# A graph-attention layer on eight cores: fillers on TensorE in the prologue, two products moved, one more block in plain fp32

## The chip, the cores and the metric

One Trainium2 chip, all 8 cores, each with its own 1024 rows of the output and no exchange between them. The metric is the device time of the slowest core in microseconds (us).

## The reference

`x` is 8192 x 256 in fp32, `adj` an 8192 x 8192 matrix of 0 and 1 in int32, `W` is 256 x 256, `a1` and `a2` are vectors.

```python
h = x @ W.T
src = h @ a1
dst = h @ a2
e = jax.nn.leaky_relu(src[:, None] + dst[None, :], negative_slope=0.2)
e = jnp.where(adj == 0, -9e15, e)
attention = jax.nn.softmax(e, axis=1)
out = _layernorm(x + attention @ h, axis=-1)
```

## The kernel before

The exponential of the leaky relu is rewritten as common factors times the larger of a number of the row and a number of the node, so that no core needs an exponential per edge. For one node `j` and all 1024 rows of a core, VectorE makes `w = min(max(row_q, node_q[j]), adj)` in one instruction (L572; the adjacency enters as the number 0 or 1, and the factors are scaled to stay below 1), and the node's other factor `node_v[j]` goes onto `x[j]`. TensorE then accumulates `acc += x_scaled.T @ w` over all nodes; `h` is never made for all nodes, since `W` is applied once at the end.

**Blocks.** The 8192 nodes are 64 blocks of 128. A block's adjacency (128 x 1024 int32, 512 KB) is one DMA into one of 8 slots; the load of block b + 8 is issued when w of block b is made. `x` comes in chunks (`X_ENDS`: 2, 2, 4, 4, 4 blocks, then 8 each), in the same SyncE queue, between the adjacency blocks (`X_AFTER`). The ring of `w` has 4 places (`RING`): w of block b + 4 waits until block b's is used (`wait_w_free`, L315): for a split block until its `w_lo` is made, for a plain one until TensorE has done the block.

**Two ways through TensorE.** A block in `WHOLE` is plain fp32: 4 matmuls of 512 columns with `w` and `x_whole` as they are, in the trace 8 records of L765. Any other block is split: ScalarE copies `w` to the rounded `w_hi` (fp32r, L498), GpSimd subtracts and makes `w_lo` (L417), and likewise `x_hi` (ScalarE, L484) and `x_lo` (GpSimd, L308) for the split blocks of a batch together. TensorE then makes three passes of 4 matmuls: `w_hi x_hi`, `w_hi x_lo`, `w_lo x_hi` (L751). The third pass alone waits for `w_lo`. Every fourth block is plain, and blocks 0 and 1.

**Batches.** Nodes' factors are made for batches: batch 0 is blocks 0 and 1, batch 1 is 2 and 3, batch 2 is 4 to 7, batch 3 is 8 to 11, batch 4 is 12 to 15, batch 5 is 16 to 19, and so on. For each: the elementwise product of `x` with `dst_vec` (L301, `x_dst_product`, in VectorE for `VEC_DST`, in GpSimd for `POOL_DST`), then ScalarE's sums over each row of it (the dots, L455, `DOTS_AT`), the exponentials `node_q` and `node_v` (L460, L461), the scaled `x` (L477, `SCALE_AT`) and `x_hi` (`X_HI_AT`). `x_work` has 3 places for batches.

**The order** is written out by hand: each engine runs over the blocks, and tables say what it does behind which block. GpSimd, behind block b: `w_lo` of b (if split), then `x_lo` of the batch in `X_HI_AT[b]`, then the product of the batch in `POOL_DST_AT[b]`. VectorE: w of b, then the product in `X_DST_AT[b]`, then the row sums (L606) of the blocks in `SUMS_AT[b]`, which lag by 3 blocks at first and catch up at blocks 7 and 8. ScalarE: `w_hi` of b, the scaling, `x_hi`, the dots. All queues are in order.

**The prologue of TensorE** (L831 on): `WARM_UPS` matmuls of 256 columns on a matrix of ones while the weights are loaded, the products of `W_a` with `a1` (L838) and `a2` (L843), and, when `rows_t` has landed, the row products `row_ps` (L744, 4 matmuls of 512 columns, 8 records), from which ScalarE makes the rows' factor (L556) and VectorE the first w (L582). Behind the last block come the sums, the product with `W` and the layer norm.

Of the kernel before, what the change touches and what calls it, by code (L numbers as in the profile page):

```python
# [39 lines left out]
P = 128  # L40
N = 8192
F = 256
# [6 lines left out]
BANK = ROWS // HALVES  # L49
# [7 lines left out]
BATCH_ENDS = [2] + list(range(QUAD, BLOCKS + 1, QUAD))  # L57
BATCHES = len(BATCH_ENDS)
LAST_WHOLE = 55
WHOLE = (0, 1, *range(3, LAST_WHOLE + 1, 4))  # L60
PARTS = tuple(b for b in range(BLOCKS) if b not in WHOLE)
WHOLE_SLOTS = 3
FIRST_STEADY = 7
# [2 lines left out]
def first_block(m):  # L66
    return BATCH_ENDS[m - 1] if m else 0
# [1 line left out]

SUMS_AT = {0: (), 1: (), 2: (), 3: (0,), 4: (1,), 5: (2,), 6: (3,), 7: (4, 5), 8: (6, 7), BLOCKS - 1: (BLOCKS - 2, BLOCKS - 1),  # L70
           **{b: (b - 1,) for b in range(9, BLOCKS - 1)}}
VEC_DST = (0, 2, 4)
X_DST_AT = {2: 2, 6: 4}
POOL_DST_AT = {2: 3, 7: 5, 11: 6}
DOTS_AT = {0: [(1, range(2))], 2: [(2, range(4))], 4: [(3, range(2))], 5: [(3, range(2, 4))],
           7: [(4, range(2))], 8: [(4, range(2, 4))], 9: [(5, range(2))], 11: [(5, range(2, 4))],
           13: [(6, range(2))], 15: [(6, range(2, 4))]}
# [2 lines left out]
for _m in range(FIRST_STEADY, BATCHES):  # L80
    POOL_DST_AT[first_block(_m) - 9] = _m
    DOTS_AT.setdefault(first_block(_m) - 7, []).append((_m, range(2)))
    DOTS_AT.setdefault(first_block(_m) - 5, []).append((_m, range(2, 4)))
    SCALE_AT[first_block(_m) - 4] = _m
    X_HI_AT[first_block(_m) - 2] = _m
WARM_UPS = 3
RING = 4
X_RING = 2 * QUAD
X_SLOTS = 3
POOL_DST = tuple(m for m in range(BATCHES) if m not in VEC_DST)  # L90
TAIL = 1
# [15 lines left out]
def gat_kernel(nc, x_quads, adj, x_rows, x_rows_t, W_a, W_t, out):  # L107
# [3 lines left out]
    with ExitStack() as ctx:  # L111
        def sb(name, shape, dt=F32):
            return ctx.enter_context(nc.sbuf_tensor(name, shape, dt))
# [26 lines left out]
        ones = sb("ones", [P, P])  # L140
# [13 lines left out]
        sum_ps = ctx.enter_context(nc.psum_tensor("sum_ps", [P, ROWS], F32))  # L154

        turned_sums = sum_ps[:, ROWS - 2 * TILES:ROWS].rearrange("p (t c) -> p t c", c=2)
        count = acc[:, 0, 1, 0:2]
# [84 lines left out]
        def batch(m):  # L242

            return range(BATCH_ENDS[m - 1] if m else 0, BATCH_ENDS[m])
# [9 lines left out]
        def parts_of(m):  # L254

            return [b for b in batch(m) if b not in WHOLE]

# [46 lines left out]
        def pool_x_lo(pool, r, m):  # L304

            pool.wait_ge(x_hi_ready, parted_before(r, m + 1))
            wait_x_place(pool, r, m)
            nc.gpsimd.tensor_tensor(x_place(x_lo, m), part_work(m), x_place(x_hi, m).bitcast(F32),  # L308
                                    ALU.subtract).then_inc(x_lo_ready, 1)

        def parts_made(r, b):

            return r * len(PARTS) + sum(n <= b for n in PARTS)

        def wait_w_free(eng, r, b):  # L315

            g = r * BLOCKS + b - RING
            if g < 0:
                return
            if g % BLOCKS in WHOLE:  # L320
                eng.wait_ge(block_done, g + 1)
# [4 lines left out]
        def wait_x_whole_free(eng, r, b):  # L326

            n = r * len(WHOLE) + WHOLE.index(b) - WHOLE_SLOTS
            if n >= 0:
                eng.wait_ge(block_done, n // len(WHOLE) * BLOCKS + WHOLE[n % len(WHOLE)] + 1)  # L330

# [79 lines left out]
        def pool_round(pool, r):  # L411
            for b in range(BLOCKS):
                if b not in WHOLE:
                    pool.wait_ge(hi_ready, parts_made(r, b))
# [4 lines left out]
                if b in X_HI_AT:  # L419
                    pool_x_lo(pool, r, X_HI_AT[b])  # L420
                if r == 0 and b in POOL_DST_AT:
                    x_dst_product(pool, nc.gpsimd, x_dst_pool, POOL_DST_AT[b])

# [23 lines left out]
        def act_dst(act, m, part):  # L447
# [3 lines left out]
            else:  # L451
                act.wait_ge(x_dst_vec, VEC_DST.index(m) + 1)
            for k in part:
# [163 lines left out]
        def vec_round(dve, r, link):  # L617
            for b in range(BLOCKS):
# [4 lines left out]
                else:  # L623
                    vec_weights(dve, b)
                if r == 0 and b in X_DST_AT:
                    x_dst_product(dve, nc.vector, x_dst_vec, X_DST_AT[b])
                for n in SUMS_AT[b]:
# [175 lines left out]
        def pe_round(pe, r):  # L803
# [23 lines left out]
                                 start=True, stop=True).then_inc(worst_counted, 1)  # L827
            pe_products(pe, r, 1)

        @block.tensor  # L830
        def _(pe):  # L831
            pe.wait_ge(constants_ready, 1)
            for _ in range(WARM_UPS):
                nc.tensor.matmul(sum_ps[:, 0:F], ones[:, :], ones[:, 0:1].to_broadcast([P, F]), start=True, stop=True)
            pe.wait_ge(weights_loaded, 16)
            for k in range(FK):
                for o in range(FK):
                    last = nc.tensor.matmul(acc[:, 0, 0, 2 * k:2 * k + 2], w_a[:, o, k * P:(k + 1) * P],  # L838
                                            w_a[:, o, F:F + 1].to_broadcast([P, 2]), start=(o == 0),
                                            stop=(o == FK - 1))  # L840
            last.then_inc(vectors_turned, 1)
            for o in range(FK):
                last = nc.tensor.matmul(acc[:, 1, 0, 0:F], w_a[:, o, F + 1:F + 2].to_broadcast([P, P]), w_a[:, o, 0:F],  # L843
                                        start=(o == 0), stop=(o == FK - 1))
            last.then_inc(vectors_turned, 1)
            pe.wait_ge(src_vec_ready, 1)
            pe_src(pe)
            pe.wait_ge(dst_vec_ready, 1)
            pe_round(pe, 0)
            pe.wait_ge(flag_ready, 1)  # L850
            flag = pe.value_load(unsafe[0:1, 0:1], min_val=0, max_val=1)
            with pe.If(flag > 0):
                wait_product_used(pe, 0, ACT_TILES[-1])
                wait_product_used(pe, 0, VEC_TILES[-1])
                pe_src(pe)
                pe_round(pe, 1)
# [32 lines left out]
```

## Time and profile before

| | |
|---|---|
| median of 3 runs | 224.16 us (223.7 to 224.49) |
| the profiled execution | 224.55 us |
| its spans, cores 0 to 7 | 222.2, 222.5, 221.6, 220.9, 220.0, 221.1, 221.1, 219.0 us |
| busy on core 1 | PE 209.7 us (94%), GpSimd 177.4 (80%), VectorE 172.4 (77%), ScalarE 131.1 (59%) |
| mean granted TensorE clock | 0.978 to 0.993 of 2.4 GHz |

Times in the trace count from the start of a core's span; the time of a run is that of its slowest core and has about 2 us more than the span. PE is TensorE, PEld its weight loads, DVE VectorE, ACT ScalarE, POOL GpSimd, SPq the queue in which SyncE issues DMAs. A row of the timeline gives a start, a length, engine, line, operation, what is written and read, its shape and a count; in brackets stands how long the engine was idle before it and who ended that. An fp32 matmul is two records. Lengths of matmul records overlap, so a stretch of matmuls is measured from start to start. The chain of waits is followed back from the last instruction.

### The profile page before, as it was taken

The numbers are of one execution on the slowest core, as the hardware profiler recorded it, in microseconds if no ns is written. First come the engines' busy times: TensorE is split into PE (matmuls) and PEld (weight loads), VectorE is DVE, ScalarE is ACT, GpSimd is POOL, SyncE is SP. The second block draws the span as 40 slices with busy tenths as digits, with TensorE's granted clock in tenths as the row PEclk, the third lists the DMA queues.
The fourth block names the chain that finished last, engine by engine and source line by source line (L and its number), as shares of the span: only waits on it lengthen the run. The fifth ranks groups of instructions, "written<-read, shape, count | busy, mean of one in ns | idle before, by whom it ended". The sixth has DMA issues, their size and how long they took to land.

```text
span 222.5 us, 2663 instructions; the slowest of 8 cores (219.0 to 222.5 us)
## 1 busy us (share of the span) xinstructions
PE 209.7 (94%) x780; PEld 147.0 (66%) x780; DVE 172.4 (77%) x182; ACT 131.1 (59%) x307; POOL 177.4 (80%) x85
## 2 busy tenths in 40 slices
PE   8699999899999999999999999999999999999950
PEld 6344676464767777676768585858585868888840
DVE  0318999999997969696959796969696978990581
ACT  2225983498667566666666666574845755361360
POOL 0022999769999999999999999999999999980210
PEclk9999999999999999999999999999999999999995
DMA  3899999999999998575856997584756400000023
GB/s 113 247 342 317 348 329 338 339 336 346 266 334 335 336 331 270 149 192 168 195 181 201 269 303 219 158 209 138 224 153 200 149 0 1 3 0 0 0 97 105
DMA packets 14949, 45.86 MB, mean 206 GB/s; under 512 B 1360, under 2 KB 3920, under 8 KB 14928
## 3 DMA queue, kind: packets, MB, share of 16 engines
q1 hardware_dynamic: 14928, 45.62, 66.1%
q8 instruction: 8, 0.13, 0.3%
q14 instruction: 13, 0.11, 0.2%
HBM read 44.57 MB, written 1.05 MB: 205 GB/s over the span
## 4 chain that ended last, share of the span: by engine, by line
PE 75%; POOL 10%; issue 5%; DMA 3%; DVE 2%; ACT 2%; SPq 0%; ACTq 0%; DVEq 0%; POOLq 0%
PE acc L751 51%; PE acc L765 19%; POOL w_lo L417 6%; DMA rows_t<-x_rows_t 3%; PE row_ps L744 3%; POOL x_work L301 2%; POOL x_lo L308 2%; PE sum_ps L799 1%; ACT res L541 1%; PE row_ps L799 1%; PE sum_ps L815 1%; DVE res L651 0%; DVE bn L679 0%; ACT row_ps L556 0%; DVE res L642 0%
## 5 line engine op out<-in xcount | busy, mean ns | idle before, releaser
L417 POOL TENSOR_TENSOR w_lo<-w,w_hi 128x1024 fp32r<-128x1024 f32 x48 | 115.0, 2432 | 5.2 <-ACT w_hi L498 5.0
L572 DVE SCALAR_TENSOR_TENSOR w<-row_ps,node_q,adj_sb 128x1024 f32<-128x1024 f32 x63 | 80.6, 1280 | 21.8 <-PE acc L765 16.9
L606 DVE SCALAR_TENSOR_TENSOR sum_ps<-w,node_v,sum_ps 128x1024 f32<-128x1024 f32 x63 | 80.6, 1280 | 0.3
L498 ACT CAST w_hi<-w 128x1024 fp32r<-128x1024 f32 x48 | 50.2, 1045 | 45.1 <-DVE w L572 45.1
L751 PE MATMUL acc<-w_hi,x_hi 128*128 128x512 f32 x192 | 57.6, 421 | 0.9 <-ACT w_hi L498 0.9
L765 PE MATMUL acc<-w,x_whole 128*128 128x512 f32 x128 | 57.5, 593 | 0.0
L751 PE MATMUL acc<-w_lo,x_hi 128*128 128x512 f32 x192 | 52.1, 392 | 1.0 <-POOL w_lo L417 0.9
L751 PE MATMUL acc<-w_hi,x_lo 128*128 128x512 f32 x192 | 51.5, 389 | 0.0
L751 PEld LDWEIGHTS acc<-w_hi,x_hi 128*128 128x128 f32 x192 | 35.8, 188 | 15.2 <-issue 9.0
L301 POOL TENSOR_TENSOR x_work<-x_sb,dst_vec 128x1024 f32<-128x1024 f32 (+1 forms) x14 | 32.7, 2333 | 13.5 <-DMA x_sb<-x_quads 13.5
L751 PEld LDWEIGHTS acc<-w_lo,x_hi 128*128 128x128 f32 x192 | 35.6, 188 | 10.2 <-POOL w_lo L417 3.0
L751 PEld LDWEIGHTS acc<-w_hi,x_lo 128*128 128x128 f32 x192 | 36.0, 188 | 7.6
L765 PEld LDWEIGHTS acc<-w,x_whole 128*128 128x128 f32 x128 | 24.1, 189 | 25.5 <-issue 23.2
L455 ACT ACTIVATE x_work<-x_work 128x256 f32<-128x256 f32 x64 | 26.1, 409 | 14.0 <-POOL x_work L301 10.9
L308 POOL TENSOR_TENSOR x_lo<-x_work,x_hi 128x768 fp32r<-128x768 f32 (+2 forms) x16 | 29.9, 1867 | 5.3 <-ACT x_hi L484 5.2
L477 ACT ACTIVATE x_work<-x_sb,node_v 128x256 f32<-128x256 f32 x47 | 20.5, 500 | 0.0
L484 ACT CAST x_hi<-x_work 128x768 fp32r<-128x768 f32 (+2 forms) x16 | 13.3, 833 | 5.4 <-PE acc L765 4.0
L455 ACT ACTIVATION_READ_ACCUMULATOR x_work<-x_work 128x1 f32 x64 | 12.0, 188 | 0.0
L428 POOL TENSOR_TENSOR res<-res,divided 128x256 f32<-128x256 f32 x3 | 2.2, 727 | 11.8 <-ACT divided L535 11.8
L744 PE MATMUL row_ps<-rows_t,src_vec 128*128 128x512 f32 x8 | 6.6, 999 | 2.0 <-DMA rows_t<-x_rows_t 2.0
L477 ACT ACTIVATE x_whole<-x_sb,node_v 128x256 f32<-128x256 f32 x13 | 6.5, 497 | 0.0
L744 PEld LDWEIGHTS row_ps<-rows_t,src_vec 128*128 128x128 f32 x8 | 2.5, 330 | 5.8 <-issue 5.8
(55 smaller groups left out, 73.5 us busy)
## 6 DMA issues: line engine op xcount, KB each, us to landing
adj_sb<-adj SPq DMA_DIRECT2D x63, 512.0 KB, 9.5
x_sb<-x_quads SPq DMA_DIRECT2D x6, 1024.0 KB, 14.0
x_sb<-x_quads SPq DMA_DIRECT2D x3, 512.0 KB, 15.4
rows_t<-x_rows_t SPq DMA_DIRECT2D x2, 512.0 KB, 7.9
res<-x_rows SPq DMA_DIRECT2D x1, 1024.0 KB, 11.0
out<-res SPq DMA_DIRECT2D x4, 256.0 KB, 2.8
x_sb<-x_quads SPq DMA_DIRECT2D x2, 256.0 KB, 6.4
adj_sb<-adj SPq DMA_DIRECT2D x2, 256.0 KB, 9.5
```

Of the source, the lines that this page charges most:

```text
L301: ops.tensor_tensor(work(m), x_blocks(m), dst_vec[:, :].unsqueeze(1).broadcast_to([P, len(batch(m)), F]), ALU.mult).then_inc(made, 1)
L308: nc.gpsimd.tensor_tensor(x_place(x_lo, m), part_work(m), x_place(x_hi, m).bitcast(F32), ALU.subtract).then_inc(x_lo_ready, 1)
L417: nc.gpsimd.tensor_tensor(w_lo[:, b % RING, :], w[:, b % RING, :], w_hi[:, b % RING, :].bitcast(F32), ALU.subtract).then_inc(lo_ready, 1)
L455: last = nc.scalar.activation(work(m)[:, k, :], work(m)[:, k, :], ACT.Copy, accum_out=dst[:, b:b + 1])
L477: last = nc.scalar.activation(to, x_sb[:, b, :], ACT.Copy, scale=node_v[:, b:b + 1])
L484: nc.scalar.copy(x_place(x_hi, m), part_work(m)).then_inc(x_hi_ready, 1)
L498: nc.scalar.copy(w_hi[:, b % RING, :], w[:, b % RING, :]).then_inc(hi_ready, 1)
L572: nc.vector.scalar_tensor_tensor(w[:, b % RING, :], row_ps[:, :], node_q[:, b:b + 1], adj_block(b).bitcast(U32), ALU.max, ALU.min).then_in ...
L606: made = nc.vector.scalar_tensor_tensor(sum_ps[:, :], w[:, b % RING, :], v, sum_ps[:, :], ALU.mult, ALU.add)
L744: last = nc.tensor.matmul(row_ps[:, at], src_vec[:, k, 0:1].to_broadcast([P, P]), rows_t[:, k, at], start=(k == 0), stop=(k == FK - 1))
L751: last = nc.tensor.matmul(acc[:, h, f, :], x_part[:, b % X_RING, f * P:(f + 1) * P], w_part[:, b % RING, h * BANK:(h + 1) * BANK], start=F ...
L765: last = nc.tensor.matmul(acc[:, h, f, :], x_whole[:, WHOLE.index(b) % WHOLE_SLOTS, f * P:(f + 1) * P], w[:, b % RING, h * BANK:(h + 1) * ...
```

## The change

Block 6 becomes a plain block, so it has no `w_hi` and no `w_lo`, and batch 2's `x_hi` and `x_lo` cover blocks 4 and 5 alone. Batch 4's product leaves VectorE (behind w of block 6) for GpSimd (behind block 5). Batch 5's product, on GpSimd, goes from behind block 7 to behind block 8. In TensorE's prologue there are four warm-ups of 256 columns instead of three, and two fillers of 512 columns between the products of `W_a` and the row products. The fillers write to `sum_ps`, which block 0's sum overwrites.

```diff
-WHOLE = (0, 1, *range(3, LAST_WHOLE + 1, 4))
+WHOLE = (0, 1, 3, 6, *range(7, LAST_WHOLE + 1, 4))
...
-VEC_DST = (0, 2, 4)
-X_DST_AT = {2: 2, 6: 4}
-POOL_DST_AT = {2: 3, 7: 5, 11: 6}
+VEC_DST = (0, 2)
+X_DST_AT = {2: 2}
+POOL_DST_AT = {2: 3, 5: 4, 8: 5, 11: 6}
...
-WARM_UPS = 3
+WARM_UPS = 4
+FILLED = 2
...
+        def pe_warm(count, n):
+
+            for _ in range(count):
+                nc.tensor.matmul(sum_ps[:, 0:n], ones[:, :], ones[:, 0:1].to_broadcast([P, n]), start=True, stop=True)
+
         @block.tensor
         def _(pe):
             pe.wait_ge(constants_ready, 1)
-            for _ in range(WARM_UPS):
-                nc.tensor.matmul(sum_ps[:, 0:F], ones[:, :], ones[:, 0:1].to_broadcast([P, F]), start=True, stop=True)
+            pe_warm(WARM_UPS, F)
...
             last.then_inc(vectors_turned, 1)
+            pe_warm(FILLED, BANK)
             pe.wait_ge(src_vec_ready, 1)
             pe_src(pe)
```

## Rows read from the trace of the kernel before

**Rows 1.** The page's chain that ended last, by engine, core 1

```profile
PE 75%; POOL 10%; issue 5%; DMA 3%; DVE 2%; ACT 2%; SPq 0%; ACTq 0%; DVEq 0%; POOLq 0%
```

**Rows 2.** The chain of waits in order of time: start, length, what, count

```profile
21.67 2.38 POOL w_lo L417
...
51.29 1.20 PE acc L751 x4
...
64.45 3.43 PE acc L765 x8
67.89 8.17 PE acc L751 x36
```

**Rows 3.** Timeline of TensorE's matmuls, core 1, blocks 7 and 8

```profile
37.51 3.59 PE L765 MATMUL acc<-w,x_whole 128*128 128x512 f32 x8
41.75 1.17 PE L751 MATMUL acc<-w_hi,x_hi 128*128 128x512 f32 x4 [0.65 <-ACT w_hi L498]
```

**Rows 4.** Timeline of GpSimd, core 1, 18 to 66 us

```profile
19.84 0.73 POOL L308 TENSOR_TENSOR x_lo<-x_work,x_hi 128x256 fp32r<-128x256 f32 x1 [4.65 <-ACT x_hi L484]
...
28.29 8.11 POOL L417 TENSOR_TENSOR w_lo<-w,w_hi 128x1024 fp32r<-128x1024 f32 x3
...
38.15 2.36 POOL L301 TENSOR_TENSOR x_work<-x_sb,dst_vec 128x1024 f32<-128x1024 f32 x1
41.69 2.40 POOL L417 TENSOR_TENSOR w_lo<-w,w_hi 128x1024 fp32r<-128x1024 f32 x1 [1.17 <-ACT w_hi L498]
...
51.19 1.84 POOL L308 TENSOR_TENSOR x_lo<-x_work,x_hi 128x768 fp32r<-128x768 f32 x1
52.99 2.37 POOL L301 TENSOR_TENSOR x_work<-x_sb,dst_vec 128x1024 f32<-128x1024 f32 x1
55.31 7.14 POOL L417 TENSOR_TENSOR w_lo<-w,w_hi 128x1024 fp32r<-128x1024 f32 x3
```

**Rows 5.** Timeline of VectorE, core 1, 18 to 66 us

```profile
20.43 1.22 DVE L301 TENSOR_TENSOR x_work<-x_sb,dst_vec 128x1024 f32<-128x1024 f32 x1
22.04 1.28 DVE L572 SCALAR_TENSOR_TENSOR w<-row_ps,node_q,adj_sb 128x1024 f32<-128x1024 f32 x1 [0.40 <-DMA adj_sb<-adj]
...
31.09 3.05 DVE L301 TENSOR_TENSOR x_work<-x_sb,dst_vec 128x1024 f32<-128x1024 f32 x1
34.06 1.27 DVE L606 SCALAR_TENSOR_TENSOR sum_ps<-w,node_v,sum_ps 128x1024 f32<-128x1024 f32 x1
35.47 1.29 DVE L572 SCALAR_TENSOR_TENSOR w<-row_ps,node_q,adj_sb 128x1024 f32<-128x1024 f32 x1
...
39.25 1.28 DVE L572 SCALAR_TENSOR_TENSOR w<-row_ps,node_q,adj_sb 128x1024 f32<-128x1024 f32 x1
```

**Rows 6.** Block 7's adjacency load in SyncE's queue, core 1: issue, time to landing

```profile
L349 SPq DMA_DIRECT2D adj_sb<-adj x1: 586/586/586, 11.1 to 11.1; - x1
...
DMA to landing us min/median/max: 19.4/19.4/19.4
```

**Rows 7.** The same of block 9's adjacency load, core 1

```profile
L349 SPq DMA_DIRECT2D adj_sb<-adj x1: 432/432/432, 18.8 to 18.8; - x1
...
DMA to landing us min/median/max: 18.7/18.7/18.7
```

**Rows 8.** Timeline of TensorE's matmuls in the prologue, core 1

```profile
5.40 2.05 PE L843 MATMUL acc<-w_a 128*128 128x256 f32 x4
9.46 6.58 PE L744 MATMUL row_ps<-rows_t,src_vec 128*128 128x512 f32 x8 [2.01 <-DMA rows_t<-x_rows_t]
```

**Rows 9.** The same of core 2, the row products

```profile
9.95 5.29 PE L744 MATMUL row_ps<-rows_t,src_vec 128*128 128x512 f32 x8 [2.33 <-DMA rows_t<-x_rows_t]
```

**Rows 10.** Core 0, slice 14 to 15: length, engines' busy time, granted clock, DMA share, GB/s

```profile
14.00:15.00 1.00, 1.00 (x3) 0.40 (x2) 0.75 (x1) 0.00 (x0) 0.87 (x1) 0.71 1.04 315
```

**Rows 11.** Load of batch 2's x in SyncE's queue, core 1: issue, time to landing

```profile
L357 SPq DMA_DIRECT2D x_sb<-x_quads x1: 438/438/438, 6.6 to 6.6; - x1
...
DMA to landing us min/median/max: 12.7/12.7/12.7
```

## The prediction, made before the changed kernel ran

> **What bounds the kernel now.** I read the page's chain first. It gives TensorE 75% of the span and GpSimd 10% [rows 1], so TensorE's work is most of the time and not all of it. In order of time the chain tells where the rest lies: from 21.67 us it runs almost only over GpSimd (its first long piece stands there), at 51.29 it passes to TensorE, and from 64.45 it alternates 3.43 us (a plain fp32 block) and 8.17 us (three split blocks, 2.72 each) without a hole [rows 2]. From 64.45 on nothing but TensorE's own work counts; whatever the change gains or loses is read at that point, the start of block 15. Between the end of the row products (9.46 + 6.58 = 16.04, below) and 64.45 TensorE has five plain blocks (0, 1, 3, 7, 11) and ten split ones, 17.15 + 27.2 = 44.4 us of work in 48.4 us. So 4.0 us are waits. One of them stands before block 8: TensorE idles 0.65 us for w_hi [rows 3].
>
> The chain names GpSimd, but one must ask what GpSimd waits for. Its w_lo of block 8 starts at 41.69 although it was free at 40.51 (38.15 + 2.36) [rows 4]. It waits for ScalarE's w_hi, and that for VectorE's w of block 8, at 39.25 [rows 5]. VectorE's rows from 22.04 to 43 lie end to end. So **VectorE bounds blocks 3 to 9**. Its queue holds one thing that is far too dear: batch 4's product at 31.09 takes 3.05 us, where the same shape took 1.22 us at 20.43 [rows 5]. At 31.09 GpSimd is inside its w_lo of block 5 (the second of the three that start at 28.29 [rows 4]); the product ends 1.1 us after that w_lo does. The three w_lo together take 8.11 us, against 7.14 for three undisturbed ones at 55.31 (2.36 from start to start, the last 2.40 long) [rows 4], so GpSimd's next one lost 1.0 us as well. The Trainium skill, page "SBUF — State Buffer", section "Who interferes with whom", gives the reason: a VectorE instruction with two SBUF inputs shares a port pair with GpSimd, and whichever starts first keeps it for its whole instruction. By that, the trace agrees, in both directions; the w and sum instructions, with PSUM operands, stay at 1.28 beside busy GpSimd.
>
> **The change part by part.** All times are of core 1, the slowest.
>
> Batch 4's product leaves VectorE. Before, the sum behind w(6) began at 34.06; now it begins at 31.09, 2.97 us sooner, and so do w(7) (35.47 to 32.50) and w(8) (39.25 to 36.28) [rows 5], if nothing else holds them. Block 7's adjacency landed at 30.5 (11.1 + 19.4) and block 9's at 37.5 (18.8 + 18.7) [rows 6, 7]; w(9) now comes near 40.1. Both are in time, by 2.0 and 2.5 us. w_lo(8) follows w(8) by 2.44 (41.69 less 39.25), so it starts at 38.72.
>
> The product's new place, GpSimd behind block 5. Take GpSimd's queue as before up to 28.29, the cautious end. w_lo(4) and w_lo(5) at 2.36 each end at 33.0, the product (2.32 from start to start [rows 4]) at 35.3. Block 6's w_lo is gone. x_lo of batch 3 (1.80) ends at 37.1, before 38.72. ScalarE's dots of batch 4 behind block 7 find their product in time. Cost: nothing, the cover being 1.6 us of idle GpSimd; without it each us would push w_lo(8) by one.
>
> Block 6 plain. TensorE pays 3.43 instead of 2.72, +0.71. GpSimd saves a w_lo, ScalarE a w_hi, and batch 2's x_lo shrinks from 768 columns to 512; between 0.73 for 256 and 1.84 for 768 [rows 4] that is 1.3, 0.5 saved. What hides the 0.71 is block 9's wait for its w_lo, which ends at 45.8 (below). If the head gains nothing, block 6 begins at 34.8 (37.51 less 2.72 [rows 3]), blocks 6, 7 and 8 end at 38.2, 41.7 and 44.4, and block 9's first two passes at 46.2: 0.4 us show. A head earlier by 0.4 us or more hides all. Bounds: 0 and +0.71 (no cover at all); I take 0, since I expect 1.3 us from the head.
>
> Batch 5's product behind block 8 instead of 7. It stood at 38.15, in idle time; now it stands between w_lo(8) and w_lo(9), both on the path. GpSimd then has no hole: w_lo(8) 38.72, product 41.08, w_lo(9) 43.40, w_lo(10) 45.8, x_lo 48.2, product 50.0, w_lo(12) 52.3, w_lo(13) 54.7, w_lo(14) 57.0 (steps 2.36, 2.32, 1.80 [rows 4]). ScalarE's dots of batch 5 behind block 9 need this product at 43.4 and stand ahead of w_hi(10); that puts w_hi(10) at about 44.8 and costs w_lo(10) 0.1, included. TensorE: block 10's third pass starts at 48.2, done 49.2 (a third of 2.72); block 11 to 52.6; block 12 waits for w_lo(12) to 54.7, done 55.6; blocks 13 and 14 end at 61.1, with their w_lo ready before. So block 15 starts at about 61.15 instead of 64.45: **3.3 us**. Of the 2.97 from VectorE none is lost, because w_lo(9) and w_lo(10) also stop waiting for w_hi, which pays for the product between them.
>
> The head. TensorE was free at 7.45 (9.46 less 2.01 idle) and then made the eight records of the row products in 6.58 us [rows 8]; at 2.4 GHz eight such records take 3.43 [rows 2], so nearly all of them ran at 1.2 GHz, though the clock column of core 1 says 1.00 in the head. Core 2 needed 5.29 [rows 9], so there it rose some 3.3 us after they began, on core 1 some 5.9 us; core 0's record shows the grant itself between its levels, 0.71, in the slice from 14 to 15 us [rows 10]. New: one warm-up more (two records of half the columns, 0.86 at 1.2 GHz), so free at 8.3; two fillers (four records) take 3.43 at 1.2 GHz or 1.72 at 2.4. Bounds for the end of the row products, 16.04 now: all slow, 8.3 + 3.43 + 6.86 = 18.6; all fast, 9.46 + 3.43 = 12.9. With a rise 3.3 to 5.9 us after the second group of w_a products begins (5.40 before [rows 8], 6.3 now), at 9.6 to 12.2, half the remaining slow time is saved: (18.6 + 9.6)/2 = 14.1 to 15.4. I take 14.7, the rows being nearest to that: 1.3 us earlier. But it **buys nothing at the end**: w(3) waits at 22.04 for block 3's adjacency (0.40 of idle [rows 5]), the queue is at its rate there, and everything after it on VectorE hangs on that. It only gives block 6 its cover on TensorE.
>
> Sum, against the profiled execution (224.55 us, span 222.5): 0 for the head, −3.3 for the four placements together: 221.25. That execution is 0.39 above the median 224.16, so I forecast 220.9 to 221.25, and write 221.0.
>
> **Rivals.** (a) *The port again, at batch 2's product.* It stays on VectorE. Now it starts at 20.43 and w_lo(2) at 21.67, just clear of each other. With the head 1.3 us earlier w(2) ends at about 18.9 and w_lo(2) could start at 20.0; the product must wait for its x, which landed at 19.3 (6.6 + 12.7 [rows 11]). VectorE wins by 0.7 us. Is x later by that, GpSimd goes first, the product ends near 20.0 + 2.38 + 1.1 = 23.5, and w(3) starts at 23.4 instead of 22.04: the gain falls by 1.3, to 222.3. For it: landings differ by more than that between cores. Against: it must happen on one of the latest cores. The rule on the port pair, as above, is what would decide. 0.17.
>
> (b) *The clock stays low through the row products.* End at 18.6, 2.5 later; w(3) had 0.4 of slack, so VectorE's queue moves by about 2.1, and TensorE's own sum is 18.6 + 45.1 = 63.7. Gain 0.8 to 1.2: 223.1. For it: core 1 was busy from 1.08 to 7.45 without getting 2.4 GHz. 0.07.
>
> (c) *Slower: the fillers hold the array and do not raise the clock.* The place is as in (b), but the rise comes only during blocks 0 and 1. TensorE's sum is then 63.7 plus half of what the rise is later than 18.6, so it passes 64.45 + 0.7 from a rise at 21.5; at 22.5 block 15 starts at 65.7 and the time is 225.4. For it: the fillers multiply ones, and matmuls of ones had not raised it on core 1. Against: on every core the row products did within 6 us, and they still run. 0.04.
>
> (d) *More.* TensorE unhindered from 14.7 would reach block 15 at 14.7 + 45.1 = 59.8, gain 4.6: 219.5. It needs adjacency 3 and batch 3's x early on all cores. 0.07.
>
> (e) *The placements cancel.* If w(8) is held where it was (a landing late by over 5 us, or a wait I do not see), the product between w_lo(8) and w_lo(9) makes block 15 start at 41.69 + 22.4 = 64.1: no change. 0.05.
>
> **Numbers.** Forecast 0.60, own range 220.4 to 221.8. Reaching to (d) below and (a) above gives 219.7 to 222.9. About 0.3% (0.7 us) is what a measurement can tell from no change; (b) is mostly faster by that. Faster 0.90, same 0.06, slower 0.04.
>
> **What would show it.** In the changed profile: no VectorE product at block 6, w(7) near 32.5 and w(8) near 36.3; GpSimd without a hole from w_lo(8) on; TensorE's last wait at block 12; block 15 at about 61.2; w(3) still waiting for a transfer although the row products end before 15.5. It is wrong if w(8) starts after 38, if a product near 20 us takes over 1.3 us on the slowest core, or if TensorE waits after 61.

## The result, and the profile after

The changed kernel takes 221.66 us (median of 4 runs, 221.54 to 222.75) against 224.28 us (median of 4, 223.7 to 224.49): a ratio of 0.9896, 95% interval 0.9873 to 0.9920, so 2.6 us less. The profiled execution is one of 221.66 us; its spans are 217.5, 218.2, 219.7, 219.8, 219.2, 217.6, 219.1 and 218.0 us on cores 0 to 7. The forecast was 221.0 us, in 219.7 to 222.9. The ratios and intervals here, though not the medians, leave out executions in a slower state (over 1.5% above the fastest of the same kernel, or one die longer at a lower clock); they are one of 223.82 us in e8, 223.89 in e9, 224.83 in e11, and 229.88 and 245.79 in e5.

Two words are used throughout: the head is TensorE's prologue up to the end of the row products, and the placements are the rest of the change, block 6 in plain fp32 and the new places of the two products.

**The chain of the slowest core.** The page's chain by engine, core 3:

```profile
PE 90%; DMA 4%; DVE 1%; ACT 1%; SPq 0%; issue 0%; ACTq 0%; DVEq 0%
```

GpSimd had 10% of it before [rows 1] and has left it on this core. The chain of waits in order of time (start, length, what, count) says what stands there instead:

```profile
1.74 8.63 DMA rows_t<-x_rows_t
...
10.50 5.37 PE row_ps L745 x8
15.87 7.03 PE acc L766 x16
...
41.38 8.44 PE acc L752 x36
...
61.45 3.43 PE acc L766 x8
```

Six plain blocks and nine split ones are 6 × 3.43 + 9 × 2.72 = 45.1 us of work, and from 15.87 to 61.45 TensorE takes 45.6 for them. Of 4.0 us of waits half a microsecond is left, half of that in the group of 8.44, where three split blocks should take 8.17. Block 15 starts at 61.45 instead of 64.45 [rows 2]. The rest of the span is 158.35 us, and was 158.05; in the kernels below it lies between 157.9 and 158.8, so it follows no part of the change.

The chain gives all of this to TensorE, but one piece in it was a wait. The timeline of the same core at block 9 (PEld is the weight load, which had been idle for 0.37 us):

```profile
44.86 1.07 PE L752 MATMUL acc<-w_hi,x_lo 128*128 128x512 f32 x4
45.88 0.76 PEld L752 LDWEIGHTS acc<-w_lo,x_hi 128*128 128x128 f32 x4 [0.37 <-POOL w_lo L418]
```

A pass takes 0.91 us from start to start, so TensorE was through with two passes of block 9 at 45.77, and began the third only at 45.88, when w_lo(9) was there.

**A second slow core has another chain.** Core 2 has a span of 219.7 us, 0.1 less. Its chain of waits, same columns:

```profile
43.44 2.41 POOL w_lo L418
45.90 3.96 PE acc L752 x16
...
61.49 3.43 PE acc L766 x8
```

and its timeline of TensorE over blocks 9 and 10:

```profile
45.90 1.21 PE L752 MATMUL acc<-w_lo,x_hi 128*128 128x512 f32 x4 [0.77 <-POOL w_lo L418]
46.94 1.09 PE L752 MATMUL acc<-w_hi,x_hi 128*128 128x512 f32 x4
...
48.79 1.07 PE L752 MATMUL acc<-w_lo,x_hi 128*128 128x512 f32 x4
49.70 3.59 PE L766 MATMUL acc<-w,x_whole 128*128 128x512 f32 x8
```

Here TensorE came in time, and waited 0.77 us for w_lo(9), which stood behind batch 5's product. Behind block 9 it waits no more: w_lo(10) was ready at 48.3 (43.44 plus two of 2.42), but TensorE's own two passes of block 10 ran to 48.79. So two limits lie close together at block 9: TensorE's own work behind a late head (two passes done at 45.77 on core 3), and w_lo(9), which the queues of VectorE and GpSimd deliver (45.88 and 45.90 on cores 3 and 2; 45.66 and 45.69 on cores 4 and 6). On all four the second is the later one. It goes back to VectorE's w(4), which waited for block 4's adjacency, here on cores 3 and 2:

```profile
24.65 1.28 DVE L573 SCALAR_TENSOR_TENSOR w<-row_ps,node_q,adj_sb 128x1024 f32<-128x1024 f32 x1 [0.33 <-DMA adj_sb<-adj]
24.68 1.28 DVE L573 SCALAR_TENSOR_TENSOR w<-row_ps,node_q,adj_sb 128x1024 f32<-128x1024 f32 x1 [0.90 <-DMA adj_sb<-adj]
```

Seven cores waited for this load (by 0.33 to 1.24 us), and on these seven block 15 starts 36.6 to 36.7 us behind w(4), although block 0 starts anywhere from 13.1 to 15.7. Core 5 alone did not wait; there TensorE's own work, 45.2 us from block 0 on, decides.

**VectorE and GpSimd.** VectorE's timeline, core 3 (two sums, of 2.67 us together, follow w(7) without a gap):

```profile
21.84 1.28 DVE L573 SCALAR_TENSOR_TENSOR w<-row_ps,node_q,adj_sb 128x1024 f32<-128x1024 f32 x1 [0.38 <-DMA adj_sb<-adj]
...
32.50 1.28 DVE L573 SCALAR_TENSOR_TENSOR w<-row_ps,node_q,adj_sb 128x1024 f32<-128x1024 f32 x1
33.70 2.67 DVE L607 SCALAR_TENSOR_TENSOR sum_ps<-w,node_v,sum_ps 128x1024 f32<-128x1024 f32 x2
36.28 1.28 DVE L573 SCALAR_TENSOR_TENSOR w<-row_ps,node_q,adj_sb 128x1024 f32<-128x1024 f32 x1
```

w(7) and w(8) start at 32.50 and 36.28, where they started at 35.47 and 39.25 [rows 5]. w(3) still waits for its adjacency on this core, and w(4) for the next one. GpSimd's timeline, the same core:

```profile
32.15 2.45 POOL L302 TENSOR_TENSOR x_work<-x_sb,dst_vec 128x1024 f32<-128x1024 f32 x1
34.52 1.86 POOL L309 TENSOR_TENSOR x_lo<-x_work,x_hi 128x768 fp32r<-128x768 f32 x1
38.72 2.36 POOL L418 TENSOR_TENSOR w_lo<-w,w_hi 128x1024 fp32r<-128x1024 f32 x1 [2.34 <-ACT w_hi L499]
41.03 2.42 POOL L302 TENSOR_TENSOR x_work<-x_sb,dst_vec 128x1024 f32<-128x1024 f32 x1
43.40 4.86 POOL L418 TENSOR_TENSOR w_lo<-w,w_hi 128x1024 fp32r<-128x1024 f32 x2
```

Batch 4's product, behind block 5, is followed by x_lo and then by 2.34 us of idle: it costs nothing. The three w_lo that took 8.11 us around VectorE's product [rows 4] are two at 27.43 in 4.79 us. From 38.72 GpSimd has no hole.

### The profile page after: what moved, and what is told of

It reads as the page before. It is cut to its first block, busy times and chain, and to the rows that moved or that the text cites. A ratio compares the mean times of both kernels' runs of the same rounds, so it can differ in the third digit from the quotient of the medians.

```text
span 219.8 us, 2663 instructions; the slowest of 8 cores (217.5 to 219.8 us)
## 1 busy us (share of the span) xinstructions
PE 208.6 (95%) x782; PEld 146.8 (67%) x782; DVE 169.4 (77%) x181; ACT 129.7 (59%) x306; POOL 175.9 (80%) x85
## 4 chain that ended last, share of the span: by engine, by line
PE 90%; DMA 4%; DVE 1%; ACT 1%; SPq 0%; issue 0%; ACTq 0%; DVEq 0%
PE acc L752 58%; PE acc L766 27%; DMA rows_t<-x_rows_t 4%; PE row_ps L745 2%; PE sum_ps L800 1%; ACT res L542 1%; PE row_ps L800 1%; PE sum_ps L816 1%; DVE res L652 0%; DVE bn L680 0%; DVE res L643 0%; ACT divided L536 0%; SPq L373 0%; SPq L358 0%; DVE std L637 0%
## 5 line engine op out<-in xcount | busy, mean ns | idle before, releaser
L418 POOL TENSOR_TENSOR w_lo<-w,w_hi 128x1024 fp32r<-128x1024 f32 x47 | 111.3, 2390 | 3.9 <-ACT w_hi L499 3.8
L573 DVE SCALAR_TENSOR_TENSOR w<-row_ps,node_q,adj_sb 128x1024 f32<-128x1024 f32 x63 | 80.6, 1279 | 22.0 <-PE acc L766 16.9
L499 ACT CAST w_hi<-w 128x1024 fp32r<-128x1024 f32 x47 | 49.1, 1044 | 41.6 <-DVE w L573 41.6
L766 PE MATMUL acc<-w,x_whole 128*128 128x512 f32 x136 | 60.9, 593 | 0.0
L752 PE MATMUL acc<-w_lo,x_hi 128*128 128x512 f32 x188 | 50.6, 390 | 0.0
L302 POOL TENSOR_TENSOR x_work<-x_sb,dst_vec 128x1024 f32<-128x1024 f32 (+1 forms) x15 | 34.9, 2324 | 14.8 <-DMA x_sb<-x_quads 14.8
L766 PEld LDWEIGHTS acc<-w,x_whole 128*128 128x128 f32 x136 | 25.7, 189 | 27.2 <-issue 25.0
L309 POOL TENSOR_TENSOR x_lo<-x_work,x_hi 128x768 fp32r<-128x768 f32 (+3 forms) x16 | 29.0, 1813 | 3.7 <-ACT x_hi L485 3.7
L485 ACT CAST x_hi<-x_work 128x768 fp32r<-128x768 f32 (+3 forms) x16 | 13.1, 818 | 5.3 <-PE acc L766 4.0
L745 PE MATMUL row_ps<-rows_t,src_vec 128*128 128x512 f32 x8 | 5.4, 836 | 2.1 <-DMA rows_t<-x_rows_t 2.1
L834 PE MATMUL sum_ps<-ones 128*128 128x256 f32 (+1 forms) x12 | 5.7, 633 | 1.1 <-DVE log_top L698 1.1
## 6 DMA issues: line engine op xcount, KB each, us to landing
x_sb<-x_quads SPq DMA_DIRECT2D x6, 1024.0 KB, 15.9
```

Source lines behind the costliest of these rows:

```text
L302: ops.tensor_tensor(work(m), x_blocks(m), dst_vec[:, :].unsqueeze(1).broadcast_to([P, len(batch(m)), F]), ALU.mult).then_inc(made, 1)
L418: nc.gpsimd.tensor_tensor(w_lo[:, b % RING, :], w[:, b % RING, :], w_hi[:, b % RING, :].bitcast(F32), ALU.subtract).then_inc(lo_ready, 1)
L485: nc.scalar.copy(x_place(x_hi, m), part_work(m)).then_inc(x_hi_ready, 1)
L499: nc.scalar.copy(w_hi[:, b % RING, :], w[:, b % RING, :]).then_inc(hi_ready, 1)
L573: nc.vector.scalar_tensor_tensor(w[:, b % RING, :], row_ps[:, :], node_q[:, b:b + 1], adj_block(b).bitcast(U32), ALU.max, ALU.min).then_in ...
L745: last = nc.tensor.matmul(row_ps[:, at], src_vec[:, k, 0:1].to_broadcast([P, P]), rows_t[:, k, at], start=(k == 0), stop=(k == FK - 1))
```

## The experiments

Eleven kernels, one of them run twice. "Block 15" is the start of TensorE's record of it, which is some 0.15 us ahead of the chain's number; the latest core's is given unless a core is named. Before has 64.30, after 61.33.

### Each part alone, and the whole without one

**e1, the head alone** (the kernel after, placements undone):

```diff
-WHOLE = (0, 1, 3, 6, *range(7, LAST_WHOLE + 1, 4))
-VEC_DST = (0, 2)
-X_DST_AT = {2: 2}
-POOL_DST_AT = {2: 3, 5: 4, 8: 5, 11: 6}
+WHOLE = (0, 1, *range(3, LAST_WHOLE + 1, 4))
+VEC_DST = (0, 2, 4)
+X_DST_AT = {2: 2, 6: 4}
+POOL_DST_AT = {2: 3, 7: 5, 11: 6}
```

> The warm-up and the two fillers alone, every placement as in the kernel before. Theory (VectorE's queue from w(3) on, released by a transfer, sets block 15): row products end at about 14.5 on most cores instead of 14.8 to 16.0, w(3) still waits for its adjacency, block 15 starts where it did; ratio 0.998 to 1.001. Rival A (the earlier start passes through to the end): 1.0 to 1.5 us less, ratio 0.993 to 0.996.

223.74 us, ratio 0.9980 (0.9965 to 0.9995): 0.4 us. Block 0 starts at 13.0 to 14.6 instead of 14.6 to 15.9, and block 15 at up to 63.17 instead of 64.30. The page's chain of its slowest core, 2, by engine:

```profile
PE 79%; POOL 10%; issue 5%; DVE 2%; ACT 2%; DVEq 0%; ACTq 0%; POOLq 0%
```

GpSimd keeps its 10%. On the five cores where block 0 starts at 14.3 or later, block 15 comes 48.2 to 48.4 us behind it, as on six cores of the kernel before, where block 0 starts anywhere from 14.6 to 15.9. So a head was passed on in the kernel before, and not stopped by w(3)'s transfer. Its core 0 shows how, beside core 1 in [rows 4] and [rows 5]; GpSimd's three w_lo and VectorE's product:

```profile
27.90 8.12 POOL L417 TENSOR_TENSOR w_lo<-w,w_hi 128x1024 fp32r<-128x1024 f32 x3
31.07 2.67 DVE L301 TENSOR_TENSOR x_work<-x_sb,dst_vec 128x1024 f32<-128x1024 f32 x1
```

On both cores the product starts at 31.1, but it ends at 33.74 here and at 34.14 on core 1. That is 5.84 and 5.85 us behind the start of w_lo(4), since it is w_lo(5) that it has to wait for. GpSimd runs without a gap from w_lo(2) to there, and w_lo(2) follows w(2), which follows the row products. So the path went from the head over GpSimd's queue into the end of the product, and VectorE's own wait at w(3) was not on it.

On the other three cores of e1, where block 0 starts at 13.0 to 14.0, the distance is 48.9 to 49.2 us; there VectorE waited for adjacency as early as w(1), 0.53 to 0.80 us. On the profiled execution block 15 is 1.1 us sooner, as rival A has it; the medians differ by 0.4 us, as the theory has it. One execution of each kernel is profiled (before 0.4 us above its median, e1 0.35 below), so the two are not reconciled.

**e2, no head** (the kernel after, with the prologue of before):

```diff
-WARM_UPS = 4
-FILLED = 2
+WARM_UPS = 3
+FILLED = 0
```

> The changed kernel with three warm-ups and no filler. Theory: the gain of the whole change stays but for at most 0.5 us (block 6 loses part of its cover on TensorE): ratio 0.990 to 0.992. Rival A: only half of the gain is left, ratio 0.994 to 0.996.

222.04 us, ratio 0.9912 (0.9885 to 0.9939). The chain of waits of its slowest core, 6:

```profile
10.35 6.74 PE row_ps L745 x8
17.08 7.02 PE acc L766 x16
...
62.40 3.43 PE acc L766 x8
```

It runs over TensorE alone, 45.3 us from 17.08 to 62.40. The times of e2 and the kernel after can't be told apart, but the trace shows another limit. On cores 1, 4, 5 and 6, where block 0 starts at 15.6 to 16.9, block 15 comes 45.3 us behind it: with the placements in, TensorE's own work passes a late head on to the end, in 3.1 us less than the 48.4 before. Block 15 is at 62.24 on core 6, 0.9 us later than in the kernel after. Together e1 and e2 give 0.998 × 0.9912 = 0.9892, the 0.9896 of the whole change.

**e3, batch 4's product alone** (the kernel before, changed so):

```diff
-VEC_DST = (0, 2, 4)
-X_DST_AT = {2: 2, 6: 4}
-POOL_DST_AT = {2: 3, 7: 5, 11: 6}
+VEC_DST = (0, 2)
+X_DST_AT = {2: 2}
+POOL_DST_AT = {2: 3, 5: 4, 7: 5, 11: 6}
```

> Batch 4's product from VectorE to GpSimd behind block 5, and nothing else. Theory: w(8) starts near 36.3 on the slowest core, but GpSimd has w_lo(4), w_lo(5), the product, w_lo(6), x_lo, batch 5's product (2.36 x 3 + 2.32 x 2 + 1.80) in line from 28.3, so w_lo(8) starts at about 41.8 as before; from there it runs without a hole, TensorE's waits at blocks 8 to 10 shrink, block 15 at 62.2 instead of 64.3: 1.5 to 2.2 us less, ratio 0.990 to 0.9935. Rival B (GpSimd bounds, VectorE does not): no gain or 1 us more, ratio 1.000 to 1.004.

223.15 us, ratio 0.9966 (0.9946 to 0.9987). GpSimd's timeline, slowest core (0):

```profile
28.33 4.80 POOL L417 TENSOR_TENSOR w_lo<-w,w_hi 128x1024 fp32r<-128x1024 f32 x2
...
39.61 2.36 POOL L301 TENSOR_TENSOR x_work<-x_sb,dst_vec 128x1024 f32<-128x1024 f32 x1
41.93 7.12 POOL L417 TENSOR_TENSOR w_lo<-w,w_hi 128x1024 fp32r<-128x1024 f32 x3
```

w_lo(8) starts at 41.93, where it started at 41.69 before [rows 4]: w(8), at 36.07 on this core and 34.7 to 36.1 over all, comes 3 us sooner than the 39.25 of core 1 before, and GpSimd, now in line from 28 us on, is not free to use it. The gain (block 15 at 62.75 at the latest) is from w_lo(9) and w_lo(10), which follow without waits. So the schedule is the theory's. The profiled execution, 222.83 us, is 1.7 us below that of the kernel before and in its range; the median, 1.0 us below, and the ratio stay short of it. The interval excludes no gain at all. For w_lo(8) itself to come sooner, GpSimd has to be relieved of block 6's w_lo as well: e4 below, which differs from e3 in block 6 and the head, has it at 37.0 to 38.3.

**e5, block 6 alone** (the kernel before, changed so):

```diff
-WHOLE = (0, 1, *range(3, LAST_WHOLE + 1, 4))
+WHOLE = (0, 1, 3, 6, *range(7, LAST_WHOLE + 1, 4))
```

> The kernel before with block 6 in plain fp32 and nothing else: batch 4's product stays on VectorE. Theory: VectorE's product still starts inside GpSimd's w_lo(5), takes near 3 us, and w(8) stays at 38 to 39.3; TensorE's 0.71 us more falls into its wait before block 8. Ratio 0.998 to 1.002. Rival D (the relief of GpSimd, a w_lo and a third of an x_lo, is what brings the gain): 1 us or more, ratio 0.996 or less.

224.06 us, ratio 0.9979 (0.9961 to 0.9998). VectorE's timeline, slowest core (3):

```profile
30.99 2.12 DVE L301 TENSOR_TENSOR x_work<-x_sb,dst_vec 128x1024 f32<-128x1024 f32 x1
...
38.22 1.28 DVE L572 SCALAR_TENSOR_TENSOR w<-row_ps,node_q,adj_sb 128x1024 f32<-128x1024 f32 x1
```

The product still falls into w_lo(5), where it takes 2.12 to 2.85 us by core. What block 6 saves GpSimd and ScalarE is worth 0.4 us by itself on the medians, not the microsecond or more of the rival, and the 0.71 us that it costs TensorE does not show.

### The port

**e6, batch 4's product on VectorE, behind w(8)** instead of on GpSimd; ScalarE's dots of batch 4 move behind block 8 with it:

```diff
-VEC_DST = (0, 2)
-X_DST_AT = {2: 2}
-POOL_DST_AT = {2: 3, 5: 4, 8: 5, 11: 6}
+VEC_DST = (0, 2, 4)
+X_DST_AT = {2: 2, 8: 4}
+POOL_DST_AT = {2: 3, 8: 5, 11: 6}
...
-           7: [(4, range(2))], 8: [(4, range(2, 4))], 9: [(5, range(2))], 11: [(5, range(2, 4))],
+           8: [(4, range(4))], 9: [(5, range(2))], 11: [(5, range(2, 4))],
```

> The changed kernel with batch 4's product back on VectorE, but behind w of block 8, where GpSimd is idle until w_hi(8) is made (its dots moved behind w_hi(8)). Theory (the port pair, not the work, made it dear): the product takes 1.2 us, w(8) stays at 36.3, w(9) moves from 40.1 to 41.3, w_lo(9) from 43.4 to 43.7: within 0.5 us of the changed kernel, ratio to the kernel before 0.989 to 0.993. Rival E (the product is slow on VectorE wherever it stands, say by the load of blocks of DMA): 3 us again, w(9) at 43.1, ratio 0.996 to 1.000.

222.63 us, ratio 0.9917 (0.9900 to 0.9934). VectorE's timeline, slowest core (5):

```profile
36.28 1.28 DVE L573 SCALAR_TENSOR_TENSOR w<-row_ps,node_q,adj_sb 128x1024 f32<-128x1024 f32 x1
37.48 1.22 DVE L302 TENSOR_TENSOR x_work<-x_sb,dst_vec 128x1024 f32<-128x1024 f32 x1
...
41.20 1.28 DVE L573 SCALAR_TENSOR_TENSOR w<-row_ps,node_q,adj_sb 128x1024 f32<-128x1024 f32 x1
```

The same instruction on the same engine, started while GpSimd is idle (its x_lo ended at 35.4, its w_lo(8) starts at 38.72), takes 1.22 us, on all eight cores 1.21 or 1.22. Started inside a w_lo it took 3.05 [rows 5]. The kernel before shows the same within one execution: on its cores 4 and 7 the product took 1.22 us in its old place. VectorE's timeline, core 4:

```profile
30.52 1.22 DVE L301 TENSOR_TENSOR x_work<-x_sb,dst_vec 128x1024 f32<-128x1024 f32 x1
```

Its w_lo(4) started at 28.20 and w_lo(5) was due 2.36 us later, at 30.56, so VectorE was first by 0.04 us; block 15 comes 46.1 and 45.9 us behind block 0 on these two cores, for 48.2 to 48.4 on the other six. The price was the overlap and not the place in the queue. The Trainium skill, page "SBUF — State Buffer", section "Who interferes with whom", says that the port pair is held exclusively for a whole instruction; by that, the trace agrees. The 1.22 us, paid behind w(8), move w(9) to 41.20 from 40.06, and TensorE waits for w_hi(9).

### Batch 5's place

**e4, batch 5's product back behind block 7**, all else as after:

```diff
-POOL_DST_AT = {2: 3, 5: 4, 8: 5, 11: 6}
+POOL_DST_AT = {2: 3, 5: 4, 7: 5, 11: 6}
```

> The changed kernel with batch 5's product left behind block 7. Theory: GpSimd idles before w_lo(8) in the changed kernel (34.5 + 1.8 to 38.7), so the product costs w_lo(8) at most 0.8 us there and frees 2.36 us between w_lo(8) and w_lo(9): TensorE's wait at block 9 shrinks, block 15 starts 0.9 us sooner than in the changed kernel; ratio to the kernel before 0.984 to 0.987 . Rival C (the move behind block 8 was a gain, since it takes the product out of w_lo(8)'s way): slower than the changed kernel by 0.5 us or more, ratio 0.991 or more.

221.10 us, ratio 0.9874 (0.9852 to 0.9896); block 15 at 60.92 on the latest core. It is 0.5 us below the kernel after, and the two intervals overlap. The trace shows why a gain may be there: GpSimd's timeline, core 0,

```profile
35.64 2.35 POOL L302 TENSOR_TENSOR x_work<-x_sb,dst_vec 128x1024 f32<-128x1024 f32 x1
38.12 2.38 POOL L418 TENSOR_TENSOR w_lo<-w,w_hi 128x1024 fp32r<-128x1024 f32 x1
41.90 2.41 POOL L418 TENSOR_TENSOR w_lo<-w,w_hi 128x1024 fp32r<-128x1024 f32 x1 [1.40 <-ACT w_hi L499]
```

has the product in its former idle time, and w_lo(9) 1.5 us sooner. Then w(9), at 39.5, is the one that is late: VectorE's catching up with the sums, two behind w(7) and two behind w(8), stands ahead of it.

**e8, the sums later** (e4, changed so; the sums lag by 3 blocks until block 11, and catch up at 12 and 13):

```diff
-SUMS_AT = {0: (), 1: (), 2: (), 3: (0,), 4: (1,), 5: (2,), 6: (3,), 7: (4, 5), 8: (6, 7), BLOCKS - 1: (BLOCKS - 2, BLOCKS - 1),
-            **{b: (b - 1,) for b in range(9, BLOCKS - 1)}}
+SUMS_AT = {0: (), 1: (), 2: (), 3: (0,), 4: (1,), 5: (2,), 6: (3,), 7: (4,), 8: (5,), 9: (6,), 10: (7,), 11: (8,), 12: (9, 10),
+            13: (11, 12), BLOCKS - 1: (BLOCKS - 2, BLOCKS - 1), **{b: (b - 1,) for b in range(14, BLOCKS - 1)}}
```

> A candidate: the changed kernel with batch 5's product behind block 7, and VectorE's row sums that catch up moved from blocks 7 and 8 to blocks 12 and 13. Theory (VectorE's queue still bounds blocks 8 to 10 once the product is gone): w(8) starts 1.2 us sooner, w(9) and w(10) 2.3 us sooner, GpSimd runs without a hole from block 4 on, TensorE waits nowhere behind block 8, and block 15 starts 45.3 us after the row products end, 0.8 to 1.4 us sooner than with batch 5's product behind block 7 alone: ratio to the kernel before 0.981 to 0.984. Rival F (TensorE's own work or the transfers bound it already): ratio 0.987 as without.

The profiled execution took 219.99 us, with block 15 at 58.9 to 59.8. TensorE ran as the theory has it, 45.2 to 45.9 us from block 0 to block 15. The median is 221.58, ratio 0.9888 (0.9848 to 0.9928), short of the theory's 0.981 to 0.984: in four of the six executions a single core stood 1 us or more above the second slowest.

**e9, a guard** (e8, with a wait in GpSimd's loop):

```diff
                 if b not in WHOLE:
+                    if r == 0 and b == 2:
+                        pool.wait_ge(x_dst_vec, 2)
```

> e8 with one wait more: GpSimd makes w_lo of block 2 only when VectorE has made batch 2's product, so the two can't be the wrong way round on any core. Theory (the single cores that stood out in e8's runs are cores on which w_lo(2) went first and held the port): no core stands out any more, the slowest core of every run stays within 1.0 us of the second slowest, the runs lie within 1.2 us of each other, and the median is 219.9 to 220.6 us (the one run of e8 in which no core stood out gave 220.0). Rival (they come from elsewhere, a core's clock or its transfers): single cores still stand out by 1.5 us or more in about half the runs, and the median stays at 221.2 to 221.9. The wait itself costs at most the 0.3 to 0.7 us by which the product is ahead anyway, and less where it is already done: nothing at the end in either case.

220.33 us, ratio 0.9836 (0.9815 to 0.9857). Five of six executions lie between 220.18 and 220.76. In the sixth, 223.89, one core stands out by 3.5 us, and in the second series (e9_again, below) one does by 1.4 in an execution of 222.17. So the theory's "no core" is wrong, and the rival's "about half" is wrong too. Among the executions that the ratios count it is 1 in 9 with the guard against 3 in 5 without it (e8). Such cores stand out, by 1.0 to 1.3 us, in some executions of before, e2, e3, e5 and e11 as well. The numbers are too few to say that the order on the port is a part of it, and of e8 and e9 no such core fell into a profiled execution.

The chain of waits of the slowest core, 3, is TensorE's from start to end (PE 95% of the page's chain):

```profile
11.25 3.43 PE row_ps L747 x8
14.71 7.10 PE acc L768 x16
...
60.11 3.43 PE acc L768 x8
```

**e10, the guard in e4**, the same edit there:

> e4 with the same wait. TensorE still waits for w_lo(10) here, so block 15 starts at 60.5 to 60.9 as in e4. Theory: 220.9 to 221.1 us, and no run above 221.5 (e4 had one of 221.94). Rival: as e4, 221.1, with single runs at 221.9 or more.

221.45 us (221.44 to 221.68), ratio 0.9888 (0.9864 to 0.9912). No core stands out by 1 us, but one execution, 221.68, is above the 221.5 that the theory names, and the median is 0.3 us above its range. Block 15 comes at 61.47 on core 0, for 60.68 in e4. That is w(4), at 24.85 for 24.07, in both behind a wait for block 4's adjacency, and not the guard, which ended 0.08 us behind the product.

### The head again

**e7, four fillers** (the kernel after, `FILLED = 4` for 2):

> The changed kernel with four fillers instead of two. Theory: they end after rows_t has landed and push the row products to end near 15.5 to 16.3 instead of 14.0 to 14.9 on most cores; w(3) would then start at 21.0 to 21.8, about where its adjacency holds it anyway, so only 0 to 0.5 us comes through at the end: ratio to the kernel before 0.989 to 0.992. Rival A (the head passes through): 1.4 us worse than the changed kernel, ratio 0.995 to 0.997.

221.93 us, ratio 0.9886 (0.9867 to 0.9904). TensorE's timeline, slowest core (6), shows what the fillers do:

```profile
8.06 4.79 PE L834 MATMUL sum_ps<-ones 128*128 128x512 f32 x8
12.69 3.59 PE L745 MATMUL row_ps<-rows_t,src_vec 128*128 128x512 f32 x8
```

The row products wait behind them until 12.69, and then run at 2.4 GHz on every core, 3.59 us. Block 0 starts at 15.6 to 16.5 on six cores, and block 15 comes 45.2 us behind it on each of these six: 61.67 at the latest. The loss that the rival expects (a ratio of 0.995 to 0.997) did not come, as block 15 was at 61.33 with two fillers already.

**e11, no head in e9** (`WARM_UPS = 3`, `FILLED = 0`), run beside e9 once more:

> e9 with the head of before (three warm-ups, no fillers). Theory: in e9 TensorE runs from block 0 on without a wait, so block 15 starts 45.2 us after block 0 on every core, and what the head loses comes back in full at the end. Without the fillers the row products end at 16.4 to 17.1 us on the slowest core (16.05 and 17.08 in before and e2) against 14.7 in e9: 1.7 to 2.4 us longer than e9, 222.0 to 222.7 us, with block 15 at 61.6 to 62.3 on the slowest core, and its chain over TensorE from the landing of rows_t. Rival (the head is worth what it was worth to the kernel before, e1): 0.4 us, 220.7, with VectorE's or GpSimd's queue between block 2 and block 10 in the chain.

> e9 once more, beside it on the same chip: 220.1 to 220.8 us, block 15 at 59.4 to 60.0.

221.52 us, ratio 0.9878 (0.9861 to 0.9896), against 220.74 us, 0.9848 (0.9808 to 0.9889). The head is worth 0.8 us here on the medians, less than the theory's 1.7 to 2.4. The two intervals overlap; that of e9's first series, 0.9815 to 0.9857, lies clear of e11's. The mechanism is as the theory says: in e11 the slowest core's chain is TensorE's from the landing of rows_t on, 45.2 to 45.3 us lie between blocks 0 and 15 on every core but core 0 (45.8), and block 15 is at 61.03. The size was wrong on both sides: without fillers the row products ended at 15.9 at the latest, not 16.4 to 17.1, and with them those of core 6 of e9_again ended at 15.54 (5.37 us for its eight records), not 14.7.

## Why the prediction was right, and where it was not

**VectorE's freed time** came to the hundredth on core 3: w(7) 32.50 and w(8) 36.28, w_lo(8) 38.72, as written. The cause, the overlap with GpSimd, is shown by e6 and by cores 4 and 7 of the kernel before, and both adjacency loads were in time. That the numbers agree so closely is in part luck. They were worked out for core 1, where w(8) came at 35.20; and what holds the queue is not w(3)'s transfer, as written, but w(4)'s, which happened to land on core 3 just where w(4) had stood on core 1 before (24.65 for 24.66).

**"VectorE bounds blocks 3 to 9"** holds for the changed kernel. In the kernel before it was true only from the end of the product on: up to there GpSimd's queue set the time, and the product's 3.05 us were the wait for it (e1).

**Batch 4's product on GpSimd costs nothing**: right, with 2.34 us of cover where 1.6 were counted. e3 shows what the cover rests on: with block 6 split it is gone, and w_lo(8) does not come sooner at all.

**Block 6 plain, hidden**: right in e5, and on core 2, whose TensorE waited 0.77 us at block 9 as it was. Core 3 did not get the earlier head that the prediction gave as the condition (15.87 for 16.04), and still TensorE was there 0.1 us before w_lo(9) (45.77 for 45.88): nothing shows, where 0.4 us was worked out for that case.

**Batch 5's product behind block 8**: GpSimd's row was right to 0.05 us throughout on core 3 (38.72, 41.03, 43.40, 48.22, 50.03, 52.35). The step that was mis-sized is TensorE's: "block 10's third pass starts at 48.2". That is when w_lo(10) is ready; TensorE, released at block 9 at 45.9, needs 1.04 us for that pass and 1.85 for two of block 10, so the third began at 48.79. Block 12 then did not wait for w_lo(12) (54.95, ready at 54.7), so half of those 0.6 us were left at block 15: 61.45 and 61.49 in the chains of cores 3 and 2, where 61.15 was forecast. The gain at that point was 3.0 us and not 3.3. e4 shows besides that this placement was not needed for the gain: without it block 15 is 0.4 us sooner in the profiled executions.

**The head.** For the end of the row products 14.7 us was written, in 12.9 to 18.6; on seven cores it was 12.8 to 14.9, and on core 3 it was 15.87. That 14.7 came near is luck in one step. The 3.3 to 5.9 us for the rise of the clock were read from the start of the row products [rows 8, 9] and then counted from the products of `W_a`, which no row supports. On core 3 the clock had risen before these (1.11 us for their four records, 2.05 on core 1) and fell again, a case that was not foreseen.

"It buys nothing at the end" was right for the changed kernel as it ran, by 0.1 us: on seven cores, 3 and 2 among them, block 15 hangs on w(4)'s transfer and not on the head. As a rule it was wrong, twice over. In the kernel before, the head was on the path, over GpSimd's queue (e1). And once the placements are in, TensorE's own 45.1 us stand right behind: with row products that end at 17.08 they decide, and block 15 is 0.9 us later (e2, on the trace; the medians can't tell). The step took VectorE's queue as the only way from the head to block 15. Rival (d)'s rule was TensorE's own work, with another head. e2 (45.3 us behind block 0), e7 (45.2) and e11 (45.3) show it on the trace; on the medians the head is 0.4 us in e1 and 0.8 in e11.

**The rivals.** (a), the port at batch 2's product, was seen in no profiled execution: VectorE came first on every core, by 0.55 us on core 2 of the kernel after and by 0.30 on core 7 of e4 (19.94 against 20.24). Its price was never read. (b), half: on core 3 alone the row products ran mostly at 1.2 GHz, as the clock fell during them. (c) did not come: even twice the fillers (e7) cost nothing that could be measured. (d), TensorE unhindered, came on core 5 of the changed kernel (45.2 us), which was not slow; e9 is this case, with block 15 at 59.95 where 59.8 was worked out, and 220.33 us where 219.5 was. (e): w(8) was held by nothing.

**The sum**: 3.0 of 3.3 us at block 15, 0.3 of it given back behind it, so 2.7 in span, 2.9 on the profiled executions (224.55 to 221.66) and 2.6 on the medians.

**What stays open** is the single cores that stand 1.0 us or more above the second slowest in some executions, among them core 4 in the kernel after's 222.75 (2.0 us). Their mean granted clock is 0.983 to 0.985 in e8 and e9_again, low as on core 3 of the kernel after (0.980), which speaks for the head; core 4 of the 222.75 has 0.990, and those of e2, e3, e5 and e11 have 0.992 to 0.995, which speaks against it. One was profiled, core 6 of e2 by 1.0 us, and there it was a late head (17.08). The larger ones were not, so their cause is not known. Open too is why the head alone is worth 1.1 us at block 15 in one pair of traces and 0.4 us on the medians.

## What to carry to other kernels

When a queue is freed, work out each other way to the same point as well: the two ways to block 9 were 0.1 us apart here, and a step that "buys nothing" before the others are made can be on the path once they are. An instruction that is too long may be one that waits inside itself: ask when it ends and beside what, not only when it starts. An elementwise instruction of VectorE on two SBUF operands is best placed where GpSimd is known to be idle, or kept in order by a wait; moved by two blocks in the same queue it cost 1.22 us instead of 3.05. Look for work ahead of the late step that nobody needs yet: batch 5's product in idle time, the late sums and the guard together (e9) are at 0.9836 and 0.9848 of the time before, against 0.9896 for the change.

## What the runs showed of the hardware

**Fillers can be too short because they run fast.** TensorE's timeline in the head of the kernel after, core 3 and then core 1:

```profile
6.48 1.88 PE L834 MATMUL sum_ps<-ones 128*128 128x512 f32 x4
```

```profile
8.06 2.96 PE L834 MATMUL sum_ps<-ones 128*128 128x512 f32 x4
10.86 3.60 PE L745 MATMUL row_ps<-rows_t,src_vec 128*128 128x512 f32 x8
```

and a table by stretch of core 3 (stretch, length, busy time of PE, PEld, DVE, ACT, POOL, then granted clock, DMA share, GB/s):

```profile
8.00:11.00 3.00, 0.86 (x2) 0.30 (x2) 0.62 (x2) 1.23 (x6) 0.00 (x0) 1.00 0.92 281
11.00:12.00 1.00, 1.00 (x3) 0.38 (x2) 0.00 (x0) 0.00 (x0) 0.00 (x0) 0.81 0.97 350
12.00:15.00 3.00, 3.00 (x5) 1.35 (x4) 0.75 (x1) 0.66 (x1) 0.00 (x0) 0.50 0.99 330
```

On core 1 the fillers start at the lower level, reach to 11.0 and hand over to the row products without a gap, which then take 3.60 us. On core 3 the higher level comes before the fillers: they are over at 8.36, TensorE idles for 2.1 us until rows_t lands, the clock still reads 1.00, and it falls to 1.2 GHz (0.50) only once the row products run, from 12 to 15 us. Core 6 of e9_again did the same (fillers over at 8.07, row products from 10.18, 5.37 us), and so did core 2 of e6 and of e10 (idle for 2.0 and 2.2 us, 5.37 us each), while core 3 of e9_again idled from 8.11 to 9.21 and kept its clock (3.67 us). With four fillers (e7) no core fell. The clock's column alone can mislead: on core 1 it reads 1.00 from 3 to 8 us too, where the products of `W_a` took 2.05 us for the same four records that took 1.11 on core 3.

**The port pair costs both ways.** Where VectorE's product is first, GpSimd's instruction is longer by about the overlap: w_lo(2) took 2.93 us on core 2 of the kernel after (it started at 20.60, VectorE's product at 20.05 + 1.23) and 3.19 on core 7 of e4, for 2.39 undisturbed.

**The clock at the end** also read 0.81 from 211 to 213 us on core 3 of the kernel after, a level between its two.
